# Where an attention kernel issues the two token halves of its weighing: one slot or two

**Profile.** How to read it: one execution, slowest core, us unless ns; L and a number is a source line. 1 busy time by engine, 2 the same in 40 slices (tenths; PEclk the granted TensorE clock), 3 DMA queues, 4 the chain that set the end, 5 groups by cost and what they waited for, 6 DMA issues and landing times.

```text
span 442.4 us, 7108 instructions
## 1 busy us (share of the span) xinstructions
PE 319.5 (72%) x2836; PEld 202.1 (46%) x2836; DVE 293.8 (66%) x529; ACT 179.6 (41%) x366; POOL 109.2 (25%) x158
## 2 busy tenths in 40 slices
PE   1676386990199726499946999899998999984470
PEld 0563353450046525346835655454554555543470
DVE  4684689999705386400051558888888898856677
ACT  2482347410336441000013245666666666562320
POOL 5761055995601010000000001111111111114013
PEclk9999998996599977589956579999999999998665
DMA  8600000002210000000000000000000000000000
GB/s 287 270 1 1 1 0 0 1 0 63 95 59 0 0 2 3 0 0 1 0 1 0 1 2 1 1 2 1 1 1 2 1 2 1 1 1 1 0 2 24
DMA packets 4901, 9.25 MB, mean 21 GB/s; under 512 B 2306, under 2 KB 2690, under 8 KB 4482
## 3 DMA queue, kind: packets, MB, share of 16 engines
q1 hardware_dynamic: 4868, 8.79, 5.5%
HBM read 8.51 MB, written 0.54 MB: 20 GB/s over the span
## 4 chain that ended last, share of the span: by engine, by line
PE 44%; DVE 43%; ACT 4%; issue 4%; POOL 3%; DMA 1%; SPq 0%; DVEq 0%; POOLq 0%; ACTq 0%
PE ps L1148 10%; PE ps L1122 7%; DVE negm L1586 7%; PE ps L1169 5%; PE ps L1154 3%; PE ps L1160 3%; DVE arena L1455 3%; DVE recipT L1602 2%; DVE arena L1456 2%; DVE arena L1458 2%; DVE sumsT L1596 2%; DVE arena L1435 2%; PE ps L1045 2%; DVE arena L1457 1%; DVE arena L1667 1%
## 5 line engine op out<-in xcount | busy, mean ns | idle before, releaser
L1586 DVE TENSOR_REDUCE negm<-ps 128x2 f32<-128x512 f32 x128 | 85.4, 679 | 29.2 <-PE ps L1148 28.3
L791 ACT ACTIVATE probT<-ps 128x512 f32<-128x512 f32 x128 | 69.5, 595 | 55.8 <-PE ps L1154 55.8
L1148 PE MATMUL ps<-wq,zr 32*128 32x256 f32 x512 | 87.5, 431 | 0.8 <-DVE negm L1586 0.8
L1154 PE MATMUL ps<-zmax,wq 32*128 32x256 f32 x512 | 79.2, 417 | 0.0
L1148 PEld LDWEIGHTS ps<-wq,zr 32*128 32x128 f32 x512 | 55.5, 198 | 28.5 <-DVE negm L1586 14.1
L594 POOL TENSOR_TENSOR o<-raw,recipT 128x256 f32<-128x256 f32 x32 | 23.6, 736 | 137.0 <-DVE recipT L1602 110.9
L1154 PEld LDWEIGHTS ps<-zmax,wq 32*128 32x128 f32 x512 | 49.5, 192 | 3.5 <-DVE zmax L1591 2.1
L1169 PE MATMUL ps<-probT,zp 128*32 128x256 f32 x512 | 41.0, 393 | 0.8 <-ACT raw L797 0.8
L1122 PE MATMUL ps<-u,arena 128*128 128x512 f32 (+42 forms) x128 | 31.3, 407 | 1.1 <-DVE u L1564 1.1
L1122 PEld LDWEIGHTS ps<-u,arena 128*128 128x128 f32 x128 | 21.5, 195 | 11.3 <-issue 6.3
L1567 DVE TENSOR_TENSOR sq<-ps,span 128x512 f32<-128x512 f32 x1 | 0.7, 692 | 32.9 <-PE ps L850 32.9
(11 more groups left out here) (324 smaller groups left out, 638.1 us busy)
## 6 DMA issues: line engine op xcount, KB each, us to landing
pack_p<-in_p SPq DMA_DIRECT2D x1, 1372.5 KB, 10.6
fwd<-in_fwd SPq DMA_DIRECT2D x1, 1024.0 KB, 8.5
inv<-in_inv SPq DMA_DIRECT2D x1, 1024.0 KB, 13.3
fwd<-mix_shifted SPq DMA_DIRECT2D x4, 256.0 KB
x<-mix_shifted SPq DMA_DIRECT2D x4, 256.0 KB
kq_fwd<-in_kq_fwd SPq DMA_DIRECT2D x1, 768.0 KB, 6.4
mphi<-in_mphi SPq DMA_DIRECT2D x1, 512.0 KB, 11.3
pack_c<-in_c SPq DMA_DIRECT2D x1, 351.5 KB, 4.5
```

Source lines behind the costliest of these rows:

```text
L791: nc.scalar.activation(probT3[:, h % 8, :], ps[:, 3 + h % 3, :], ACT.Exp, scale=float(C) ** -0.5).then_inc(sem("exp3"), 1)
L1148: return mm(ps[:, h % 3, t * N:(t + 1) * N], zr[r, q // 4 * N + t * P:q // 4 * N + (t + 1) * P], wq[r, q % 8, :], start=True, stop=True, t ...
L1154: return mm(ps[:, 3 + h % 3, c * N:(c + 1) * N], wq[r, q % 8, c * P:(c + 1) * P], zmax3[r, q % 2, :], start=True, stop=True, tile_position ...
L1586: V.tensor_reduce(negm[:, h // 4 % 2, :, 32 * (h % 4)], ps[:, h % 3, :].rearrange("p (t n) -> p t n", t=2), AX_X, ALU.max, negate=True).th ...
```

**Old kernel.**

| what | before |
|---|---|
| median of three runs | 443.83 us (443.25 to 444.31) |
| the profiled execution: time, span | 444.21 us, 442.4 us |
| TensorE busy over the span | 319.5 us (72%) |
| VectorE busy over the span | 293.8 us (66%) |
| ScalarE busy over the span | 179.6 us (41%) |
| L1586 row maxima, x128 | 85.4 us busy, 29.2 us idle before them |
| L1169 weighing, x512 | 41.0 us busy |
| L797 copy of the product, x32 | 11.9 us busy, 9.4 us idle before them |

**Reference program.**

```
def _L3_attn_ref(x, Wk, Wq, Wv, Wu, bu):
    ...
    dot = jnp.einsum('bthe,bshe->bhts', q, k)
    att = jax.nn.softmax(dot, axis=-1)
    out = jnp.einsum('bhts,bshe->bthe', att, v).reshape(b, t, h * e)
    return out @ Wu + bu
```

**Modification.** Half 1 of the weighing is issued in the odd slot right behind half 0, so an even slot ends with the turn of the maxima alone. ScalarE copies the product at the start of the next even slot, one slot earlier than before.

```diff
             for k in range(PAIRS + LAG + 5):
-                if k % 2 and 0 <= (k - WEIGHED3 - 2) // 2 < QUADS3:
-                    weighed_tokens((k - WEIGHED3 - 2) // 2)
+                if k % 2 == 0 and 0 <= (k - WEIGHED3 - 1) // 2 < QUADS3:
+                    weighed_tokens((k - WEIGHED3 - 1) // 2)
...
                 if k % 2 and 0 <= (k - WEIGHED3) // 2 < QUADS3:
                     if k == WEIGHED3:
                         pe.wait_ge(sem("zp_ones"), 1)
-                    weigh_tokens((k - WEIGHED3) // 2, 0)
-                if k % 2 == 0 and 0 <= (k - WEIGHED3 - 1) // 2 < QUADS3:
-                    weigh_tokens((k - WEIGHED3 - 1) // 2, 1)
+                    for c in range(2):
+                        weigh_tokens((k - WEIGHED3) // 2, c)
```

**Estimate beforehand.** TensorE and VectorE were taken to bound each other (17.12 and 16.06 of 18.40 us per batch). Delays of 1.06 less 0.3 gave 0.75 us x 8 batches, about 6 us: 449.5 us, slower, range 444.0 to 453.0.

**After the run.** Slower: a run takes 0.68% more time than it did.

The kernel with the change takes 446.7 us (median of four runs, 446.23 to 446.85), against 443.54 us before (four runs, 442.99 to 444.31): a ratio of 1.0068, 95% interval 1.0050 to 1.0086. It is about 3 us slower.

A forecast was written before the change was run, and what follows sets the result against it.

The forecast's parts named there:

- nothing comes back where the half leaves: Behind the turn of the maxima: moving half 1 away saves nothing, since TensorE would wait for zmax until about 330.00 anyway.
- the full 0.57 us of a half arrives in the odd slot, less the wait ahead of the turn: Odd slot: even scores and turn come later by 0.57 us less TensorE's wait there, about 1.06 us per batch.
- the place behind the low tokens: Slot whose weighing at 327.31 stands on the chain of waits: no wait to give, so the full 0.57 us.
- The three other places of a batch: Odd slots with waits of 0.52, 0.30 and an estimated 0.4 us ahead of the turn: delays of 0.05, 0.27, 0.17.
- The 0.3 us per batch taken off for sooner row maxima: Deduction for row maxima that start sooner behind the early plain scores: 0.3 us off the 1.06 per batch.
- The arrival costs forecast, 1.06 us: Odd slots of one batch: the four delays, 0.05 + 0.27 + 0.17 + 0.57, about 1.06 us.
- The loop's ends: First and last parts of the loop: they make the cost a little less than 0.75 us x 8 batches, 6 us.
- The other side, a gain to 434 us: Plain scores 0.57 us earlier halve VectorE's idle time: about 1.2 us x 8 won, 434 us; chance of faster 0.16.
- ScalarE's earlier copy: Product copied one slot earlier: takes away a wait of VectorE that seldom ends last; no size given.

**Why the forecast held in direction, and where its terms were off.**

**The main cause.** A quad is four heads and takes two slots, that is, turns of the loop. Half 1 of its weighing, for the second 128 tokens, had stood in the even slot, where TensorE must wait anyway for VectorE's zmax, the tokens plus the maxima that TensorE has just turned. Moved to the odd slot, it left that wait open and lengthened a stretch in which TensorE had less to wait for than the half takes. The wait of the scores less maximum for zmax rose from 2.1 to 17.3 us over the loop, and a batch from 18.35 to 18.90 us. The proof is a pair of kernels that read the zmax of the quad before: without the wait for the newest zmax the same move makes the kernel 4.1 us faster (441.7 to 437.6 us), with it 3.0 us slower (443.7 to 446.7 us). One place is an exception: in the quad behind VectorE's low tokens the move costs 0.21 us even without that wait (4.54 to 4.75), and 0.31 with it.

**That nothing comes back where the half leaves** held. It was read from two rows of the timeline before: zmax ended at 330.00 and the scores started at 329.91, so the half filled a wait that would have been there without it. What it left out is that the later even scores delay zmax too, since VectorE makes it behind the first row maxima of the even slot: at the turn behind the output rows, zmax started 0.45 us behind the turn before (319.76 to 320.21) and 0.69 after (301.12 to 301.81).

**That the full 0.57 us of a half arrives in the odd slot, less the wait ahead of the turn,** was mis-sized. Behind half 0 the second half takes 0.43: sixteen matmuls in a row take 1.00 us, two separate groups of eight 2 x 0.57. Further, the place behind the low tokens, which was to have no wait to give, gave about 0.1 us: from the start of its even scores to the turn it took 1.12 us before (327.88 to 329.00) and 1.01 after (309.53 to 310.54). So from the start of the weighing to the turn this place went from 1.69 (327.31 to 329.00) to 2.01 us (308.53 to 310.54), 0.32 more and not 0.57.

**The three other places of a batch** (nothing carried, keys, output rows) were forecast at +0.05, +0.27 and +0.17 us. They measured -0.13, +0.18 and +0.19. The first has the wrong sign: a quad whose odd slot carries nothing has room for the longer weighing (its turn starts at 305.46, just behind the maxima, which VectorE ends at 305.40), so the earlier plain scores are a gain there: VectorE's row maxima come 1.94 us behind the turn (301.12 to 303.06) instead of 2.07 (301.41 to 303.48).

**The 0.3 us per batch taken off for sooner row maxima** was a guess with no row behind it, set against the prediction's own remark that TensorE does not wait for them. They did come sooner, but paid only in the place that carries nothing, 0.13 us. The arrival costs forecast, 1.06 us, were too high (0.31 + 0.18 + 0.19 = 0.68), and the deduction too high as well; 0.75 us per batch was forecast and 0.55 measured. That the two errors partly cancel is luck, and for the whole kernel 449.5 us was forecast, about 6 us more than before, where 446.7 came, 3.2 more.

**The loop's ends** were given only "a little less" than eight full batches, and they took back more. Six whole batches give 6 x 0.55 = 3.3 us. Against that, the second quad of the loop fell from 6.97 to 6.28 us with a granted clock that rose sooner, the two behind it from 4.52 and 4.50 to 4.34 and 4.31, and two quads of the last batch, which carries no keys, from 4.49 and 4.50 to 4.31; the last one rose by 0.12. From the first turn of the maxima to the last the profiled executions take 145.65 and 147.63 us, 1.98 apart, as their spans are 2.0 apart. The medians are 3.2 apart; where the runs without a profile spend the rest is not shown.

**The other side, a gain to 434 us,** rested on half 1 standing on the chain of waits right behind the turn. It stood there, but with zmax as the next releaser at the same moment. VectorE's idle time did not fall either: it waited 28.3 us for TensorE's plain scores before, 29.6 after. A gain from the move came only without the wait for the newest zmax, and it was 4.1 us.

**ScalarE's earlier copy** was held to matter little, and in the loop it did not: with both halves in the odd slot and the copy left where it was, the quads took the same times. At the loop's end VectorE's work on the last sums started 0.7 us later in that kernel, which took 447.75 us.

**What to carry to other kernels.**

Before an instruction is taken off the chain of waits, look for what would release the next one if it were gone. Here a row that ended within 0.1 us of it showed that the instruction was a filler, and moving it away won nothing there. Then price the place where it lands by the wait that stands there, place by place of the loop, since here the same move won 0.13 us in one quad and lost 0.31 in another. A wait that hides behind filler can be tested by reading an older buffer, which turns its price into a measured time, in a kernel that serves for the measurement alone.

**What the runs showed of the hardware.**

Eight weighing matmuls, each on 32 of the array's columns, took 0.57 us as a group, sixteen in a row 1.00, and sixteen right behind the output rows, which have the same 128 x 32 shape, 0.86. So a group took 0.14 us more when it came behind another shape: 0.43 + 0.14 and 0.86 + 0.14. The chain after the change has both forms:

```profile
317.58 0.57 PE ps L1178 x8
318.15 0.86 PE ps L1169 x16
...
327.43 1.00 PE ps L1169 x16
```

The Trainium skill, "TensorEngine Tiling (Array Packing)", section "Tiling Modes", says that a change of the tiling mode drains TensorE; the 0.14 us between the two forms agrees with it, though no run here shows the drain by itself.

The granted clock near the loop's start was the lower level, 0.50, in all kernels, with TensorE busy all the time ahead of the rise in the two shown here, and it rose at different moments. Before the change:

```profile
259.00:260.00 1.00, 1.00 (x12) 0.43 (x8) 0.00 (x0) 0.00 (x0) 0.00 (x0) 0.50 0.00 0
260.00:261.00 1.00, 1.00 (x14) 0.38 (x10) 0.76 (x2) 0.72 (x2) 0.00 (x0) 0.88 0.00 0
```

After it:

```profile
255.00:257.00 2.00, 2.00 (x16) 0.99 (x13) 1.32 (x2) 0.97 (x3) 0.00 (x0) 0.50 0.00 0
257.00:258.00 1.00, 1.00 (x20) 0.40 (x12) 0.00 (x0) 0.69 (x2) 0.00 (x0) 0.87 0.00 0
```

The second quad took 6.97 us before and 6.28 after, 6.31 with only TensorE's half of the change, and 6.60 and 7.32 with the older zmax in the old and the new order. The new order has both the shortest and the longest, so the order alone does not set the moment; what does stays open. These quads lie up to 1.04 us apart. The 7.32 us are of one of the two longer executions of the last kernel (438.45 and 438.66 us; the others took 436.41 and 436.82), and no trace shows the two shorter ones.
